# A vision tower's expert layers: three PSUM pairs in rotation, and a last batch that ends by halves

## The edit

- Layer-1 and layer-2 products from batch 1 on draw from the three pairs `Sp[0]`, `Sp[1]` and `PTB` in rotation: each block takes the pair whose last holder is the oldest, and waits for that holder's reader (`bank_free`).
- In the last batch the third layer is written in two halves of 256 columns; copy, turn, addition and store are done for each half. The second-layer pair of the block (7, 1) takes the sums, and the pairs of (7, 2) and (7, 3) take the two half turns.
- The sum, turn and addition of the batch before it (b = 6) stand behind the last batch's gating and products.
- The last batch's store is four transfers of 64 KB instead of one of 256 KB.

```diff
@@ -186,8 +186,6 @@
         MM = pb("MM", [128, 2 * CH])
         M0, M1 = MM[:, 0:CH], MM[:, CH:2 * CH]
         L1p = [[Sp[i][:, CH * c:CH * c + CH] for c in range(2)] for i in range(2)]
-        L2p = [[PTp[0][:, :], PTp[1][:, :]], L1p[0]]
-        yP = [[M0, M1], L1p[1]]
         Q0, Q1 = L1p[1]
 
 
@@ -290,11 +288,40 @@
         L1_AT = {b: (range(10 + 3 * b, 12 + 3 * b), range(12 + 3 * b, 13 + 3 * b)) for b in range(1, 5)}
         L1_AT.update({5: (range(25, 27), range(27, 29)), 6: (range(29, 31), range(31, 32)), 7: ((), ())})
 
+        PAIR = {"low": Sp[0], "high": Sp[1], "turns": PTB, "sums": MM}
+        bank_of = {("l2", 0, p): "sums" if p == 1 else "turns" for p in range(NPAIR)}
+        bank_of.update({("l1", n): "turns" if n < 4 else ("low", "high")[n % 2] for n in range(13)})
+        bank_of["l2", 1, 0] = "turns"
+        held_by = {"low": ("l1", 12), "high": "last_turn", "turns": ("l2", 1, 0)}
+        earlier = {("l2", 1, 0): ("l2", 0, 3)}
+        for b in range(1, NB):
+            for block in ([("l2", b, 0), ("l2", b, 1)] + [("l1", n) for n in L1_AT[b][0]] + [("l2", b, 2)]
+                          + [("l1", n) for n in L1_AT[b][1]] + [("l2", b, 3)]):
+                if block == ("l2", 1, 0):
+                    continue
+
+                pair = next(name for name in held_by if not (False))
+                bank_of[block], earlier[block] = pair, held_by.pop(pair)
+                held_by[pair] = block
+        YL = bank_of["l2", NB - 1, 1]
+
+        LAST_TURNS = [bank_of["l2", NB - 1, 2], bank_of["l2", NB - 1, 3]]
+
+        def y_pair(b):
+
+            return PAIR[YL if b == NB - 1 else "sums"]
+
+        def y_bank(b, half):
+
+            return y_pair(b)[:, CH * half:CH * half + CH]
+
+        def halves_of(pair):
+
+            return [PAIR[pair][:, 0:CH], PAIR[pair][:, CH:2 * CH]]
+
         def l2_bank(b, p):
 
-            if (b, p) == (0, 1):
-                return yP[0]
-            return L2p[p % 2 if NPAIR * b + p >= NPAIR * (NB - 1) - 1 else 0]
+            return halves_of(bank_of["l2", b, p])
 
         def place(t):
 
@@ -315,7 +342,7 @@
         NMID = 4
 
         def l1_bank(n):
-            return PTB if n < NMID else Sp[n % 2]
+            return PAIR[bank_of["l1", n]]
 
         block = ctx.enter_context(nc.Block())
 
@@ -372,11 +399,18 @@
 
             sp.wait_ge(oc_done, 1)
             sp.dma_start(out[:, 0, :], Oc[:, :]).then_inc(st_cls, 16)
-            with sp.Fori(0, NB // 2) as j:
+            with sp.Fori(0, NB // 2 - 1) as j:
                 store(2 * j, 0)
                 store(2 * j + 1, 1)
+            store(NB - 2, 0)
+            for h in range(2):
+                sp.wait_ge(o_done, NB + h)
+                dst = out[NB - 1, 1:1 + S, :].rearrange("(c i p) d -> p c i d", c=2, i=QG)
+                src = O32[1][:, :, :].rearrange("p (c i) d -> p c i d", c=2)
+                for c in range(2):
+                    sp.dma_start(dst[:, c, 2 * h:2 * h + 2, :], src[:, c, 2 * h:2 * h + 2, :]).then_inc(st_out[1], 16)
             sp.wait_ge(st_out[0], at(8 * NB))
-            sp.wait_ge(st_out[1], at(8 * NB))
+            sp.wait_ge(st_out[1], at(8 * NB + 48))
             sp.wait_ge(st_cls, 16)
 
 
@@ -888,7 +922,7 @@
             def y_copy(b):
                 act.wait_ge(l3_ready, at(4 * b + 4))
                 act.wait_ge(tr_ready, at(b - 1))
-                copy(yT[b % 2][:, :], Q0 if b == NB - 1 else M1).then_inc(y_done, 1)
+                copy(yT[b % 2][:, :], y_bank(b, 0 if b == NB - 1 else 1)).then_inc(y_done, 1)
 
             act.wait_ge(pe_steps, nth("c_l3", 1))
             copy(yTc[:, :], M1[0:64, 128:136]).then_inc(act_steps, 1)
@@ -900,7 +934,10 @@
                 y_copy(b - 1)
                 for n in (*L1_AT[b][0], *L1_AT[b][1]):
                     h1_wide(n)
-            y_copy(NB - 1)
+            for h in range(2):
+                act.wait_ge(l3_ready, 4 * NB + h)
+                act.wait_ge(tr_ready, NB - 2)
+                copy(yT[1][:, CH // 2 * h:CH // 2 * h + CH // 2], y_bank(NB - 1, h)[:, 0:CH // 2]).then_inc(y_done, 1)
 
 
         @block.vector
@@ -1261,14 +1298,14 @@
 
             def y_sum(b):
                 dve.wait_ge(y_done, at(b + 1))
-                dve.tensor_tensor(yT[b % 2][:, :], yP[b // (NB - 1)][0], yT[b % 2][:, :], ALU.add).then_inc(ysum_done, 1)
+                dve.tensor_tensor(yT[b % 2][:, :], y_bank(b, 0), yT[b % 2][:, :], ALU.add).then_inc(ysum_done, 1)
 
             def out_add(b):
                 dve.wait_ge(tr_ready, at(b + 1))
                 dve.wait_ge(hw_done, at(2 * b + 3))
                 dve.wait_ge(st_out[b % 2], at(16 * (b // 2)))
                 dve.tensor_tensor(O32[b % 2][:, :, :].rearrange("p (c i) d -> p c (i d)", c=2),
-                                  (Sp[1] if b == NB - 1 else MM)[:, :].rearrange("p (c s) -> p c s", c=2)[:, :, 0:QG * D],
+                                  y_pair(b)[:, :].rearrange("p (c s) -> p c s", c=2)[:, :, 0:QG * D],
                                   Hb(b).rearrange("p (c i) d -> p c (i d)", c=2), ALU.add).then_inc(o_done, 1)
 
             dve.wait_ge(pe_steps, nth("q_wb", 1))
@@ -1285,14 +1322,23 @@
             for b in range(1, NB):
                 gated(b, 0)
                 gated(b, 1)
-                y_sum(b - 1)
+                if b < NB - 1:
+                    y_sum(b - 1)
                 gated(b, 2)
                 if b == NB - 1:
                     gated(b, 3)
+                    y_sum(b - 1)
                 out_add(b - 1)
                 if b < NB - 1:
                     gated(b, 3)
-            out_add(NB - 1)
+            for h in range(2):
+                dve.wait_ge(tr_ready, NB + h)
+                dve.wait_ge(hw_done, 2 * NB + 1)
+                dve.wait_ge(st_out[1], 8 * NB - 16)
+                dve.tensor_tensor(O32[1][:, :, :].rearrange("p (c i) d -> p c (i d)", c=2)[:, :, 2 * D * h:2 * D * h + 2 * D],
+                                  PAIR[LAST_TURNS[h]][:, :].rearrange("p (c s) -> p c s", c=2)[:, :, 0:2 * D],
+                                  Hb(NB - 1).rearrange("p (c i) d -> p c (i d)", c=2)[:, :, 2 * D * h:2 * D * h + 2 * D],
+                                  ALU.add).then_inc(o_done, 1)
 
 
         @block.tensor
@@ -1570,17 +1616,27 @@
                                         start=(e == 0), stop=(e == NEXP - 1))
                 ins.then_inc(pe_steps, 1)
 
+            def bank_free(block):
+
+                before = earlier[block]
+                if before == "last_turn":
+                    pe.wait_ge(e2t_done, NB)
+                elif before[0] == "l1":
+                    pe.wait_ge(h1_done, 2 * before[1] + 2)
+                else:
+                    pe.wait_ge(t_done, 8 * before[1] + 2 * before[2] + 2)
+
             def layer1(n, free=None):
                 b, p = n // NPAIR, n % NPAIR
                 pe.wait_ge(e2t_done, b + 1)
                 if n < NMID:
                     pe.wait_ge(pt_done, free)
+                elif n < 13:
+                    pe.wait_ge(h1_done, 2 * n - 2)
                 else:
-                    pe.wait_ge(h1_done, 2 * n - 2)
+                    bank_free(("l1", n))
                 if n == 12:
                     pe.wait_ge(act_steps, nth("q_bcc", 3))
-                if n == 13:
-                    pe.wait_ge(e2t_done, NB)
                 for s in range(2):
                     for c in range(2):
                         rows = slice(64 * c, 64 * c + 64)
@@ -1691,10 +1747,10 @@
                     pe.wait_ge(dve_steps, nth("q_wbc", 1))
                 elif b == 0 and p == 2:
                     pe.wait_ge(t_done, 2)
+                elif b == 0:
+                    pe.wait_ge(t_done, 6)
                 else:
-                    pe.wait_ge(t_done, at(8 * b + 2 * p - (2 if NPAIR * b + p >= NPAIR * (NB - 1) - 1 else 0)))
-                if (b, p) == (NB - 2, 3):
-                    pe.wait_ge(h1_done, 8 * (NB - 1) + 6)
+                    bank_free(("l2", b, p))
                 pe.wait_ge(h1_done, 8 * b + 2 * p + 2)
                 for c in range(2):
                     for s in range(2):
@@ -1711,18 +1767,21 @@
                 elif j == 0 and b < NB - 1:
                     pe.wait_ge(o_done, b)
                 elif j == 0:
-                    pe.wait_ge(h1_done, 8 * NB)
+                    pe.wait_ge(t_done, 8 * b + 4)
                 pe.wait_ge(t_done, at(8 * b + 2 * j + 2))
                 if b == NB - 1:
-                    for c in range(2):
-                        ins = pe.matmul(Q0[64 * c:64 * c + 64, :], Wof[:, 2 * j + c, :], t2[b % 2][2 * j + c],
-                                        start=(j == 0), stop=(j == NPAIR - 1), skip_group_check=True)
-                    ins.then_inc(l3_ready, 1)
+                    for h in range(2):
+                        for c in range(2):
+                            ins = pe.matmul(y_bank(b, h)[64 * c:64 * c + 64, 0:CH // 2], Wof[:, 2 * j + c, :],
```

(29 more changed lines are left out.)

## The computation

```python
feat = jnp.mean(x, axis=0)
w = jax.nn.softmax(feat @ Wr + br, axis=-1)
h = jnp.einsum('bfd,edh->bfeh', x, W1) + b1
h = jax.nn.relu(_bn(h, g1, be1, m1, v1))
h = jnp.einsum('bfeh,ehk->bfek', h, W2) + b2
h = jax.nn.relu(_bn(h, g2, be2, m2, v2))
y = jnp.einsum('bfeh,ehd->bfed', h, Wo) + bo
return jnp.einsum('bfed,fe->bfd', y, w)        # added to the residual h
```

## The kernel as it stood

| | us |
|---|---|
| median of three runs (363.9 to 367.44) | 364.19 |
| the profiled execution's own time | 364.89 |
| its span | 363.0 |
| TensorE busy (PE) | 341.9, 94% of the span |
| VectorE busy (DVE) | 262.6, 72% |
| ScalarE busy (ACT) | 196.2, 54% |

### Profiler output for the unedited kernel

One profiled execution on the slowest core, in us unless ns is written; L12 is line 12 of the kernel. 1 busy time (PEld: TensorE's weight loads), 2 busy tenths in 40 slices (PEclk: granted clock), 3 DMA queues, 4 the chain that ended last, 5 costly groups with the idle time before them and its releaser, 6 DMA issues.

```text
span 363.0 us, 8696 instructions
## 1 busy us (share of the span) xinstructions
PE 341.9 (94%) x3062; PEld 163.1 (45%) x3062; DVE 262.6 (72%) x583; ACT 196.2 (54%) x404; POOL 130.9 (36%) x202
## 2 busy tenths in 40 slices
PE   4889999999999999999999999899999999999984
PEld 2665435445445445445445645544454333333321
DVE  3221967879989979989979989968735566766662
ACT  0124647556656657657657588765854434345310
POOL 7051121634554553563563563545606500000000
PEclk9999999999999999999999999999989999999999
DMA  6999850911901900900000000000000011110012
GB/s 157 219 218 207 155 101 2 214 20 45 192 0 43 190 1 12 218 1 0 2 1 3 0 2 0 3 2 0 3 1 2 2 31 29 33 29 13 20 31 58
DMA packets 28993, 20.47 MB, mean 56 GB/s; under 512 B 12280, under 2 KB 28832, under 8 KB 28960
## 3 DMA queue, kind: packets, MB, share of 16 engines
q1 hardware_dynamic: 28352, 19.91, 27.5%
q10 hardware_dynamic: 608, 0.12, 0.2%
HBM read 17.93 MB, written 2.10 MB: 55 GB/s over the span
## 4 chain that ended last, share of the span: by engine, by line
PE 87%; issue 4%; ACT 3%; DVE 3%; POOL 1%; DMA 1%; SPq 0%; DVEq 0%; POOLq 0%; ACTq 0%
PE Sp L1439 15%; PE PTB L1451 8%; PE MM L1494 8%; PE PTB L1703 7%; PE MM L1725 7%; PE Sp L1587 6%; PE MM L1361 6%; PE MM L1364 5%; PE MM L1423 2%; PE MM L1338 2%; PE MM L1342 2%; PE Sp L1310 2%; PE PTB L1410 1%; PE Sp L1753 1%; PE PTB L1462 1%
## 5 line engine op out<-in xcount | busy, mean ns | idle before, releaser
L1439 PE MATMUL Sp<-eT,G 64*64 64x512 f32 x512 | 63.3, 600 | 0.7 <-issue 0.6
L596 ACT ACTIVATE PT<-PTB 128x512 f32<-128x512 f32 (+3 forms) x88 | 38.7, 485 | 40.9 <-PE PTB L1451 38.2
L452 POOL TENSOR_SCALAR_AFFINE_SELECT EP<-EP 128x128 f32<-128x128 f32 x64 | 24.8, 388 | 94.4 <-ACT EP L659 86.5
L965 DVE TENSOR_SCALAR_CACHE_REDUCE EP<-Sp,sr 128x1024 f32<-128x1024 f32 x32 | 40.3, 1279 | 6.3 <-PE Sp L1439 6.0
L965 DVE TENSOR_SCALAR_CACHE_REDUCE SN<-Sp,sr 128x1024 f32<-128x1024 f32 x32 | 39.9, 1278 | 2.6 <-PE Sp L1439 2.6
L1439 PEld LDWEIGHTS Sp<-eT,G 64*64 64x64 f32 x512 | 17.2, 132 | 32.3 <-issue 31.6
L975 DVE SCALAR_TENSOR_TENSOR SN<-SN,EP 128x384 f32<-128x384 f32 (+7 forms) x32 | 27.3, 854 | 3.9 <-ACT EP L666 2.6
L1494 PE MATMUL MM<-PT,e 128*64 128x512 f32 (+3 forms) x168 | 30.1, 494 | 0.0
L1587 PE MATMUL Sp<-E2T,W1f 64*64 64x512 f32 x224 | 29.8, 628 | 0.0
L1259 DVE SCALAR_TENSOR_TENSOR EP<-PTB,negc,PTd 128x512 f32<-128x512 f32 x28 | 19.7, 745 | 13.6 <-PE PTB L1703 13.6
L666 ACT ACTIVATE EP<-SN,negm 128x256 f32<-128x256 f32 (+6 forms) x31 | 23.3, 752 | 0.0
(11 more groups left out here) (341 smaller groups left out, 673.3 us busy)
## 6 DMA issues: line engine op xcount, KB each, us to landing
XW<-in_x_dram SPq DMA_DIRECT2D x6, 1024.0 KB, 10.4
X<-in_x_dram SPq DMA_DIRECT2D x6, 1024.0 KB, 9.5
out_dram<-xc SPq DMA_DIRECT2D x8, 256.0 KB, 2.6
XW<-in_x_dram SPq DMA_DIRECT2D x2, 576.0 KB, 7.7
X<-in_x_dram SPq DMA_DIRECT2D x2, 576.0 KB, 13.6
XW<-in_x_dram SPq DMA_DIRECT2D x2, 448.0 KB, 11.0
X<-in_x_dram SPq DMA_DIRECT2D x2, 448.0 KB, 14.1
EP<-in_L_tok_W_dram SPq DMA_DIRECT2D x2, 144.0 KB, 3.1
```

Of the source, the lines that this page charges most:

```text
L452: pool.affine_select(out=blk_, in_=blk_, compare_op=ALU.is_ge, fill=0.0, base=0, pattern=[[-1, 128]], channel_multiplier=1).then_inc(tri_d ...
L596: return act.activation(dst, src, ACT.Copy)
L965: dve.tensor_scalar(W4[p % 4], Sp[p % 2][:, :], -SCALE, sr[q][:, place(t), 0:1], ALU.mult, ALU.min, accum_out=negm[q][:, t:t + 1]).then_in ...
L1439: ins = pe.matmul(Sp[p % 2][64 * s:64 * s + 64, CH * c:CH * c + CH], G[q][rows, 128 * t + 64 * s:128 * t + 64 * s + 64], eT[q][rows, :], **ON)
```

## A guess before measuring

TensorE was taken to bound the stretch where the change acts. 1.0 us for the rotation, 1.5 for the ending and perhaps 0.2 for smaller last transfers made 2.7 off 364.2: 361.5 us, range 360.5 to 362.8.

## On the chip

The edit saved 0.89% of the run time.

| | before | after |
|---|---|---|
| median (8 runs each), us | 365.78 | 361.51 |
| ratio of the times, 95% interval | | 0.9911 [0.9881, 0.9940] |
| profiled execution: its time, us | 364.89 | 362.17 |
| its span | 363.0 | 360.3 |
| TensorE busy | 341.9 (94%) | 340.5 (94%) |

The kernel became faster: by the ratio 365.78 x 0.0089 = 3.3 us, with 2.2 to 4.4 for the interval; the two medians lie 4.3 us apart. The arithmetic is the same before and after. The busy time of VectorE and ScalarE stays, that of TensorE falls by 1.4 us, and the waits listed for TensorE go away.

What follows compares the result with a forecast made beforehand.

Steps and rivals of the forecast that it cites:

- the rotation: Batches 1 to 4, fourth second-layer product: 0.40 us less 0.14 each, about 1.0 in all, upper bound 1.6.
- the ending: After 350.5 us: the span ends near 361.5 instead of 363.0, so 1.5 of 1.9 us remain.
- smaller last transfers: Last batch's store: perhaps 0.2 us more gained.
- The cost feared against it: First-layer products sharing pairs with the gating each wait 0.7 us in six batches: 366.9 us; chance of slower 0.04.
- The last third layer: Last batch: VectorE's gating pairs, 1.41 us each, run to 354.75; the last product ends near 355.7, 2 us earlier.
- Additions and stores: End: VectorE finishes near 358.0 instead of 359.87; both batches' stores come together, 1.2 us each, ending at 360.7.
- The halves: Last batch: two half turns take 0.37 us each and two half additions 0.35 each, behind the seventh batch's.

## Afterwards

### Why the prediction was right, and where its steps were not

The kernel went from 365.78 to 361.51 us, ratio 0.9911 [0.9881, 0.9940]. Between profiled executions it is best compared from the first third-layer product, near 282 us, to the end of the span: 80.58 us before and 78.00 after, 2.58 less. The causes are two, and they add up. With the rotation of the PSUM pairs alone that stretch took 79.38, 1.20 less than before; with the new ending alone it took 79.19, 1.39 less. In the new ending it is the late place of the seventh batch's sum and turn that pays: with both put back to their old place and the rest unchanged, the end came 0.91 us later and TensorE's wait of 1.2 us for that sum was back. With the halves of the last batch undone instead, the end came 0.14 us earlier, which one trace of each does not tell from nothing.

The prediction took 2.7 us off, 1.0 for the rotation, 1.5 for the ending and 0.2 for smaller last transfers; 2.58 was measured in the traces. Both causes were named beforehand, and their sizes were nearly right. That the sum came out this close is partly luck: the rotation gave 0.2 more than was counted, and the ending gave less, as the 0.2 did not come. That the time itself, forecast as 361.5, came out within 0.01 us is luck altogether. The forecast started from 364.19, a median of three runs, and over eight runs the median before was 365.78, so that the medians moved by 4.3 us.

- **The rotation.** The prediction held that in batches 1 to 4 the fourth second-layer product waits for VectorE to read the third out of the same pair, that another pair removes 0.40 us of this, and that 0.14 comes back because the third layer then waits for the output addition: 1.0 us in all. So it was. From the end of the third product to the end of the fourth it took 2.18 us instead of 2.58, the third-layer products behind it went from 1.72 to 1.86, and the batches came 10.07 us apart instead of 10.35. Four times 0.28 is 1.1; the run with the rotation alone showed 1.20. The cost feared against it, first-layer products waiting for VectorE because both now share pairs, did not appear: no wait of TensorE is listed from 284 us to the end.
- **The last third layer.** It was forecast to end 2 us earlier once TensorE no longer waits for the seventh batch's sum, with VectorE's three gating pairs as the bound. Counted from the first third-layer product it ended 3.1 us earlier with the whole change (at 72.25 instead of 75.33) and 1.9 earlier with the new ending alone (73.41). That is the wait of 1.24 us and the turn of 0.69 that stood in front of it. The size was right, the bound was not: the gating pairs ended at 353.31 and the third layer at 354.55, 1.24 later, where only its last quarter, 0.9 us, had to stand behind them. TensorE ran from the last second-layer product into 3.60 us of third layer without a gap; TensorE itself was the bound.
- **Additions and stores.** The last addition was to end 1.9 us earlier by the new ending, with 0.4 of it given back because the stores of both batches come together. With the new ending alone the additions ended 77.45 - 75.46 = 1.99 us earlier, and the end came 1.39 earlier: 0.6 was given back. The stores' collision is 0.4 of that: with the seventh batch's store left out the end came 0.42 us earlier in the changed kernel, and 0.38 earlier in the one with the last batch whole. The rest, about 0.2, is of the size that four transfers cost more than one.
- **Smaller last transfers.** The prediction saw perhaps 0.2 us more in them. This step was wrong. From the last addition to the end it took 3.30 us with four transfers of 64 KB and the seventh batch's store left out, and 3.22 with that store done early; one transfer of 256 KB took 3.00 to 3.13. With no other store under way, the four moved 131 GB/s at a DMA share of 0.57, one each 0.5 us, where one of 256 KB reached 226 GB/s at 0.99. The first of the four does start earlier, by a half addition, but that is eaten up: without the seventh batch's store the end came at 77.58 with halves and four transfers and at 77.48 with neither. The Trainium skill, page "DMA: Bandwidth & Descriptors", section "Measured (HBM→SBUF, 128 partitions, SWDGE, issued from GpSimd)", has 138 GB/s for 64 KB against 341 for 1 MB and advises larger batches. That table is of loads issued by another engine, and no run here has one; what the stores of this case share with it is the direction, 131 GB/s for the smaller transfer and 226 for the larger.
- **The halves.** The sum took the split copy, turn and addition at their halved lengths and never asked what whole ones would cost in the same place. They cost 0.16 us at the last addition: behind the late turn, TensorE turns the seventh batch while ScalarE copies the last sum, so only 0.16 us of waiting is left for halves to fill. With the turn in its old place the additions ended 0.69 us earlier with halves and four transfers than without (75.69 against 76.38), the end 0.47 earlier (78.91 against 79.38). So on top of the rotation each part of the new ending pays alone, the halves with their four transfers 0.47 us and the late turn 1.52 (77.86 against 79.38); with the late turn there, the halves add nothing. The simpler kernel, with late turn and rotation but a whole last batch, was as fast as the changed one (ratio to before 0.9903 [0.9870, 0.9936]).

What stays open is why four transfers are issued only every 0.5 us, whether the issues or the data set that pace, and why the issues are longer (2.20 against 1.92 us for the four) behind another store.

### What to carry to other kernels

Before splitting the last piece of work into halves, look whether the engines behind it already have other work to overlap with: here the late turn of the batch before filled the same gap, and with it the halves were worth nothing. Price a final store by its number of transfers as well as by its bytes, and ask what other store it will run into once computation ends earlier: here four transfers cost 0.2 to 0.3 us more than one, and the store ahead 0.4. A rotation over three buffers removes a wait on the latest reader; look at the next wait in the row, for it can give part of the gain back, as here 0.14 us of 0.40.

### What was not expected of the hardware

Four stores of 64 KB in a row moved at 131 GB/s, a DMA share of 0.57, with nothing else under way; one of 256 KB from the same tile moved at 226 GB/s.
